# Who makes the fp32 copy of the first feed-forward product: ScalarE in place of VectorE

**Profiler page.** One profiled execution on the slowest core, in us unless ns is written; L12 is line 12 of the kernel. 1 busy time (PEld: TensorE's weight loads), 2 busy tenths in 40 slices (PEclk: granted clock), 3 DMA queues, 4 the chain that ended last, 5 costly groups with the idle time before them and its releaser, 6 DMA issues.

```text
span 2587.8 us, 60427 instructions
## 1 busy us (share of the span) xinstructions
PE 2249.9 (87%) x22224; PEld 1658.1 (64%) x22224; DVE 1884.5 (73%) x3691; ACT 1669.2 (65%) x4110; POOL 1278.9 (49%) x1533
## 2 busy tenths in 40 slices
PE   2799999989999999899999999999888676778996
PEld 1577667766776676677777666777666444555764
DVE  4777777777777777877777777777777776664653
ACT  0567777656777766666776657667655666676652
POOL 5355555445455544454554545545444444684443
PEclk8899999999999999999999999999999988899998
DMA  6332332224223322422232333222222244243431
GB/s 158 66 87 53 79 66 51 51 50 103 50 51 76 71 53 50 103 50 50 50 72 61 66 66 60 50 50 50 50 50 50 66 105 91 53 106 124 157 124 45
DMA packets 174506, 185.41 MB, mean 72 GB/s; under 512 B 38160, under 2 KB 146576, under 8 KB 174224
## 3 DMA queue, kind: packets, MB, share of 16 engines
q1 hardware_dynamic: 167056, 164.77, 30.0%
q0 software_dynamic: 7168, 16.92, 2.2%
HBM read 129.20 MB, written 52.43 MB: 70 GB/s over the span
## 4 chain that ended last, share of the span: by engine, by line
PE 59%; DVE 17%; issue 8%; ACT 6%; POOL 5%; DMA 4%; SPq 0%; POOLq 0%; DVEq 0%; ACTq 0%
PE ps_c L884 14%; PE ps_c L893 12%; PE ps_a L809 6%; PE ps_a L790 4%; PE ps_s L747 3%; PE ps_s L750 3%; PE ps_st L761 3%; PE ps_st L762 3%; PE ps_c L831 3%; ACT shift L632 3%; DVE c_x L1009 3%; DMA out_dram<-ks,e_idx 2%; DVE negm L1087 2%; PE ps_c L820 1%; PE ps_st L893 1%
## 5 line engine op out<-in xcount | busy, mean ns | idle before, releaser
L535 POOL TENSOR_TENSOR pr_lo<-pr 128x512 f16<-128x512 f32 x640 | 691.0, 1080 | 1029.4 <-ACT pr L661 1025.2
L632 ACT ACTIVATE shift<-mask_ts,negm 128x128 bf16<-128x128 bf16 x2560 | 811.9, 391 | 172.6 <-DVE negm L1087 172.6
L1087 DVE TENSOR_REDUCE negm<-ps_s 128x4 f32<-128x512 f32 x640 | 437.3, 684 | 200.4 <-PE ps_s L750 200.1
L661 ACT ACTIVATE pr<-ps_st 128x512 f32<-128x512 f32 x640 | 372.1, 581 | 139.7 <-PE ps_st L762 139.6
L884 PE MATMUL ps_c<-c_xt,w1s 128*128 128x512 f16 x1728 | 400.1, 381 | 28.0 <-DVE c_xt L1175 24.2
L761 PE MATMUL ps_st<-ident,shift 128*128 128x128 bf16 x2560 | 366.3, 223 | 28.6 <-ACT shift L632 28.6
L762 PE MATMUL ps_st<-qs,ks 128*128 128x128 f16 x2560 | 366.0, 223 | 0.0
L893 PE MATMUL ps_c<-w2s,hid 128*128 128x256 f16 x3072 | 355.9, 272 | 0.0
L893 PEld LDWEIGHTS ps_c<-w2s,hid 128*128 128x128 f16 x3072 | 290.9, 98 | 32.2
L761 PEld LDWEIGHTS ps_st<-ident,shift 128*128 128x128 bf16 x2560 | 255.6, 100 | 72.5 <-ACT shift L632 33.2
L884 PEld LDWEIGHTS ps_c<-c_xt,w1s 128*128 128x128 f16 x1728 | 159.3, 98 | 205.3 <-DVE c_xt L1175 26.5
(11 more groups left out here) (133 smaller groups left out, 3644.3 us busy)
## 6 DMA issues: line engine op xcount, KB each, us to landing
stack_d<-qk_hl SPq DMA_DIRECT2D x80, 512.0 KB, 2.8
qs<-stack_d SPq DMA_DIRECT2D x160, 256.0 KB, 4.8
ks<-stack_d SPq DMA_DIRECT2D x320, 128.0 KB
raw_f<-in_L_tok_w_dram SPq DMA_DIRECT2D x8, 1024.0 KB, 6.1
raw_f<-in_L_ffn_W_dram SPq DMA_DIRECT2D x8, 1024.0 KB, 5.5
pr<-in_L_ffn_W_dram SPq DMA_DIRECT2D x7, 1024.0 KB, 6.5
out_dram<-x SPq DMA_DIRECT2D x8, 512.0 KB, 5.9
tokens_d<-c_x SPq DMA_DIRECT2D x4, 512.0 KB, 5.2
```

What stands on the lines that cost most here:

```text
L535: nc.gpsimd.tensor_tensor(pr_lo[:, s % 4].rearrange("p h t -> p (h t)"), flat, hi_view(flat), ALU.subtract).then_inc(p_lo, 1)
L632: last = nc.scalar.activation(shift[:, u % 2, h, :], mask_ts[:, :], ACT.Identity, bias=negm[:, u % 4, h:h + 1])
L661: nc.scalar.activation(pr[:, s % 4], ps_st[s % 2][:], ACT.Exp, scale=SCORE).then_inc(p_exp, 1)
L1087: V.tensor_reduce(negm[:, u % 4, :], ps_s[u % 2][:], AX_X, ALU.max, negate=True).then_inc(mx, 1)
```

**Starting point.**

- time, median of 3 runs (lowest to highest): 2591.59 us (2589.52 to 2596.45)
- profiled execution: its time, its span: 2589.62 us, 2587.8 us
- mean granted TensorE clock: 0.963 of full speed
- busy: TensorE, VectorE, ScalarE, GpSimd: 87%, 73%, 65%, 49% of the span
- L681, ScalarE `hid<-ps_c,b1c` x256: 175.9 us, 687 ns each; idle before 122.8 us
- L1178, VectorE `act<-ps_c,b1c` x256: 185.1 us, 745 ns each; idle before 89.5 us
- L884, TensorE `ps_c<-c_xt,w1s` x1728: 400.1 us, 381 ns each; idle before 28.0 us
- busy in 1305 to 1319 us (`f1` slots of a step): TensorE 14.00, VectorE 11.21, ScalarE 10.48 us
- busy in 1319 to 1333 us (`f2` slots of it): TensorE 14.00, VectorE 9.68, ScalarE 7.20 us

**Reference program.**

```python
for l in range(L):                       # L = 4
    ...
    x = x + (ctx @ w_proj[l] + b_proj[l])
    h2 = _layernorm(x, ln2_w[l], ln2_b[l])
    ff = jax.nn.relu(h2 @ w1[l] + b1[l]) @ w2[l] + b2[l]
    x = x + ff
```

**Modification.** For each `f1` product ScalarE used to write the fp16 high half straight from PSUM, then VectorE evaluated the same bias and relu from PSUM into the fp32 tile `act32` and freed the bank, and after that subtracted the high half. Now ScalarE evicts PSUM into `act32` and frees the bank, then makes the high half from `act32`; VectorE does only the subtraction, which now waits for the high half. The wait for the `act32` buffer moves to ScalarE.

```diff
@@ scalar, step @@
                         if j == 0:
                             act.wait_ge(s_bias_c, lc * 3 + 3)
-                        nc.scalar.activation(hid[:, 0, j, :], bank[:, :], ACT.Relu, bias=b1c[:, j:j + 1]).then_inc(c_hi, 1)
+                        wait(act, c_lo, c * KF + max(j - 1, 0))
+                        nc.scalar.activation(act32[:, j % 2, :], bank[:, :], ACT.Relu, bias=b1c[:, j:j + 1]).then_inc(c_free, 1)
+                        act.wait_ge(c_free, uc(c, False) + k + 1)
+                        nc.scalar.activation(hid[:, 0, j, :], act32[:, j % 2, :], ACT.Copy).then_inc(c_hi, 1)
@@ vector, step @@
+                    if kind == "f1":
+                        continue
                     order = k + 1 if k < 2 else k - 1
                     dve.wait_ge(c_hi, hc(c, C != "t") + order)
                     if kind == "ct":
                         V.tensor_tensor(cxt[:, j, 1, :], bank[:, :], cxt[:, j, 0, :], ALU.subtract).then_inc(c_free, 1)
                     elif kind == "t":
                         V.tensor_tensor(c_xt[:, j, 1, :], bank[:, :], c_xt[:, j, 0, :], ALU.subtract).then_inc(c_free, 1)
-                    else:
-                        wait(dve, c_lo, c * KF + max(j - 1, 0))
-                        V.tensor_scalar(act32[:, j % 2, :], bank[:, :], b1c[:, j:j + 1], 0.0, ALU.add, ALU.max).then_inc(c_free, 1)
                 for k, kind, j in c_uses(C, s):
                     if kind == "f1":
-                        dve.wait_ge(c_free, UC + k + 1)
+                        dve.wait_ge(c_hi, hc(c, False) + k - 1)
                         V.tensor_tensor(hid[:, 1, j, :], act32[:, j % 2, :], hid[:, 0, j, :], ALU.subtract).then_inc(c_lo, 1)
```

**After the run.** The edit hardly moved the run time (+0.17%).

| | before | after |
|---|---|---|
| median of 20 runs (lowest to highest) | 2589.77 us (2583.73 to 2596.45) | 2594.18 us (2590.95 to 2599.63) |
| ratio to before, 95% interval | 1 | 1.0017 (1.001 to 1.0024) |
| span of the profiled run | 2587.8 us | 2594.3 us |
| `f1` eviction pair on ScalarE | 687 ns | 675 + 630 ns |
| VectorE busy, ScalarE busy | 1884.5, 1669.2 us | 1732.9, 1802.1 us |

What follows compares the result with a forecast made beforehand. TensorE was taken to bound the kernel where the change acts. Lateness of 0.7 us in 32 tower steps, 22 us, less 2 us for weight-splitting steps, gave 2591.6 + 20 = 2612 us, range 2592 to 2638.

Steps and rivals of the forecast that it cites:

- the lateness in an ordinary step: At the score product of a tower step: TensorE waits 0.7 us for ScalarE's shifts.
- VectorE's freed 185 us: Feed-forward products: one VectorE operation fewer in each of 256, 745 ns each, 185 us together, none on the path.
- the earlier bank release: Feed-forward products: the PSUM bank is freed earlier, which gains nothing because TensorE did not wait for it.
- the late shifts: ScalarE's shifts for the score product at 1322.07 begin at 1321.5 and end at 1322.8; TensorE waits 0.7 us.
- the last low half is late at the same time: End of the feed-forward slots: the last low half comes about 0.7 us late, together with the shifts, so no addition.
- the cost of a pair: ScalarE's eviction plus copy per product: 1.30 us (0.72 and 0.58), making a slot 4.3 us against TensorE's 3.7.
- the time at which TensorE wants the shifts: Score product in the looked-at step: placed at 1322.07, with the first ScalarE eviction at 1306.03.
- the same loss in all 32 steps, less 2 us: Tower steps: 0.7 us lost in each of 32, 22 us, less 2 us for weight-splitting steps, net 20 us.
- a gain of 2 us in four steps that split weights: Four tower steps that also split layer weights on VectorE: VectorE gains there, 2 us off the loss.

**Why the prediction was wrong: the direction held, the size did not.**

The forecast was 2612 us, 20 us slower; the change cost 4.4 us (2589.77 to 2594.18 us, ratio 1.0017, interval 1.001 to 1.0024), which is inside the 0.3% band that I had given only 0.21. The time lies at the low end of the range of 2592 to 2638 us. Two terms failed: the lateness in an ordinary step was half of the forecast, and five steps that were to lose about 1.5 us in all gained instead.

**The main cause of the outcome.** ScalarE now needs 4.13 us for a slot with two first feed-forward products, where TensorE needs 3.7 us. It starts each step with a lead that lasts for all but the last of the four slots. There the shifts for the next score product, and the last low half, come late, and an ordinary tower step grows from 28.50 to 28.87 us. That is 9.6 us over 27 steps. The five other tower steps became 3.0 to 5.5 us shorter, and this takes back a third to over half of the loss. The backlog is shown from both sides: one more ScalarE copy per step raised the step by 0.51 us (29.38 us) and the kernel to 2610.88 us; handling only the fourth product as before, which takes 0.66 us from ScalarE, brought the step to 28.43 us and the kernel to 2581.47 us, 0.9964 of the time before (0.9951 to 0.9976). Who evicts the last products is not the cause, since they were untouched in that run.

**Right: what bounds the stage and which wait decides.** I had said that TensorE sets the pace, that neither VectorE's freed 185 us nor the earlier bank release is on the path, that the late shifts decide, and that the last low half is late at the same time without adding. For ordinary steps this held. With the second product made to wait two matmuls later for its low half, the step stayed at 28.87 us, and the chain went from the shifts to TensorE directly.

**Wrong: the size of the lateness.** I forecast that the shifts would end 0.7 us after TensorE could use them; the step lost 0.37 us. The term that failed is the cost of a pair, eviction plus copy: I took 1.30 us from the expert stage, and with it 4.3 us for a slot. Measured were 1.24 and 4.13 us. The second of the two intervals I read there, 0.58 us, was not ScalarE's own: a first feed-forward product takes TensorE 1.30 us (2.60 us for two), so those pairs were paced by TensorE. Where ScalarE is not waiting, the copy gives way to the next eviction after 0.54 us. The trace of the kernel before has this too, in the same expert stage:

```profile
2405.16 0.63 ACT L715 ACTIVATE hid<-act 128x512 f16<-128x512 f32 x1
2405.70 0.67 ACT L712 ACTIVATE act<-ps_c,e_b1c 128x512 f32<-128x512 f32 x1
```

In all the shifts end 16.18 us after the step's first eviction and not 16.77. That alone would leave under 0.2 us. A second error went the other way: the time at which TensorE wants the shifts I had read from the chain as 16.04 us after the first eviction, and its timeline has 15.88. With the 0.06 us from the end of the shifts to the first matmul the sum is 0.73 - 0.59 + 0.16 + 0.06 = 0.36 us. So small a difference between backlog and lead takes over every error of the two in full.

**Wrong: the same loss in all 32 steps, less 2 us.** Only 27 steps lose it. I allowed for a gain of 2 us in four steps that split weights, set against a loss of 0.7 us in each. Only three of them have a feed-forward part; there is no loss in them, and a gain of 1.4 to 3.0 us in all. In the last two steps, which I had counted as losing 0.7 us each, 1.6 to 2.5 us came back in sum. The forecast had about 19 us for the 27 steps and 1.5 us more for the five; measured were 9.6 us more and 3.0 to 5.5 us less. The sum with measured terms: 9.6 - (1.4 to 3.0) - (1.6 to 2.5) = 4.1 to 6.6 us.

**Wrong in the reason for the gain.** I had put the gain in the weight steps down to VectorE's work there getting done sooner with less to do. That the 2 us come near the measured gain is luck. With VectorE loaded again by one operation per product, those five steps kept their gain against before (113.2 us for the three, 28.77 us for each of the last two). What the timelines show is a shorter wait of TensorE for VectorE's context division: before, it waited 1.38 us in a weight step and 0.92 us in each of the last two for VectorE to divide the attention output by its row sums, and only 0.22 us for a bank of the feed-forward product. The division now comes 1.44 and, by the first profile of before, 0.87 us earlier. Of that, 0.84 us is one VectorE operation (the weight split, 1.26 to 0.42 us; the rotary addition, 1.53 to 0.69 us) that no longer runs beside a GpSimd subtraction, since a busier ScalarE makes GpSimd start later. It is so in every profile, but no run moved the GpSimd operation alone. The granted clock is not the reason: in the weight steps it was 0.92 to 1.00 of full speed before and 0.91 to 0.95 after.

**What to carry to other kernels.**

When work moves to an engine with spare time, compare its new cost per slot with the bounding engine's, and multiply the excess by the number of slots in a row: what counts is whether the lead at the start outlasts the stretch. Here some of the moved work was free. Moving eight of eight products lost 0.17% and moving seven of eight won 0.36%; which one stays matters as much, since the sixth left behind cost more than none (28.97 us a step) and the fourth nothing. Take the interval between two instructions only from rows where the engine itself sets the pace, and the time at which an engine wants an input from its timeline. Look also at what a later instruction of one engine will no longer collide with: by the timelines, five steps gained here because a GpSimd operation came later.

**What the runs showed of the hardware that was not expected.**

A VectorE operation that began 0.18 us after a GpSimd subtraction took 1.26 us, and 0.42 us with none beside it (the weight split); an addition of two SBUF operands took 1.53 us in place of 0.69 (the rotary sum, begun 0.2 to 0.3 us after a GpSimd subtraction). This was on the path in the kernel before, where the context division that TensorE waits for stood behind it. The subtraction of two SBUF operands of 128x512 on VectorE took 0.69 us in most places and 0.82 us where it overlapped a GpSimd addition, which itself took 1.18 us in place of 0.73. From the timelines of the kernel after, VectorE and then GpSimd:

```profile
1316.22 0.82 DVE L1184 TENSOR_TENSOR hid<-act,hid 128x512 f16<-128x512 f32 x1 [1.02 <-ACT hid L684]
```

```profile
1310.81 0.73 POOL L520 TENSOR_TENSOR x<-x,row 128x256 f32<-128x256 f32 x1
...
1316.45 1.18 POOL L520 TENSOR_TENSOR x<-x,row 128x256 f32<-128x256 f32 x1
```

The Trainium skill, page "SBUF — State Buffer", section "Who interferes with whom", says that a VectorE instruction with two SBUF inputs contends with a GpSimd instruction that reads SBUF. The trace agrees, with 0.82 against 0.69 us and 1.18 against 0.73 us. By the change VectorE's subtractions moved under GpSimd's additions, whose mean rose from 735 to 842 ns. The longer subtraction did not hold up ScalarE, whose next instruction started 0.54 us after a copy beside it (1316.80 to 1317.34) as elsewhere.
